# Every third expert tile transposed by DMA in slots of its own, and expert results stored from ScalarE's queue

## The diff under test

Tiles 2, 5, 8, ... 38 (13 of 39) are no longer transposed on TensorE and copied by ScalarE: a transposing DMA, issued by SyncE, writes `xgT` from `xg`. `xg` and `xgT` grow from three slots to four; tiles turned by TensorE use slots 0 and 1, those turned by DMA slots 2 and 3. A transposing DMA waits for the gather of its tile and for the product that last read its slot of `xgT`. The stores of the results are issued by ScalarE after each relu. The load of the first output weights on SyncE's queue comes at tile 20 of its loop instead of 15.

```diff
--- before.py
+++ after.py
@@ -160,8 +160,8 @@
         kvr = hi_part(30720, 1024 * RING_KV).rearrange("p (r n) -> p r n", r=RING_KV)
 
         be = hi_part(0, 8192, F32).rearrange("p (e d) -> p e d", e=NE)
-        xgT = hi_part(16384, 3072).rearrange("p (r s k c) -> p r s k c", r=RING, s=2, k=KT)
-        xg = hi_part(20480, 3072).rearrange("p (r n) -> p r n", r=RING)
+        xgT = hi_part(16384, 4096).rearrange("p (r s k c) -> p r s k c", r=4, s=2, k=KT)
+        xg = hi_part(20480, 4096).rearrange("p (r n) -> p r n", r=4)
         hot_row = hi_part(24576, 4096).rearrange("p (j c) -> p j c", j=TOP * NT)
         y = hi_part(24576, 3072, F32).rearrange("p (r d) -> p r d", r=RING)
 
@@ -271,8 +271,9 @@
         hot_done, hot_used = sem("hot_done"), sem("hot_used")
         source_ready, routed = sem("source_ready"), sem("routed")
         we_hi, we_ready = sem("we_hi"), sem("we_ready")
-        xg_loaded = [sem(f"xg_loaded{i}") for i in range(RING)]
+        xg_loaded = [sem(f"xg_loaded{i}") for i in range(4)]
         xg_filled, xgT_done = sem("xg_filled"), sem("xgT_done")
+        xgT_turned = [sem(f"xgT_turned{i}") for i in range(2)]
         y_filled, y_out, relu_done = sem("y_filled"), sem("y_out"), sem("relu_done")
         y_stored = [sem(f"y_stored{i}") for i in range(RING)]
         yg_loaded = [sem(f"yg_loaded{i}") for i in range(RING)]
@@ -316,6 +317,19 @@
 
         HI_AT, LOW_AT, TURN_AT, COPY_AT, ROW_AT = ({f: t for b in range(1, B) for f, t in tile_at(first, b).items()}
                                                   for first in (3, 4, 5, 6, 5))
+
+        def by_dma(i):
+
+            return i % 3 == 2
+
+        def tile_slot(i):
+            return 2 + i // 3 % 2 if by_dma(i) else i % 3
+
+        def use_of_slot(i):
+            return i // 6 if by_dma(i) else i // 3
+
+        def turned_before(i):
+            return i - i // 3
 
         def q_turn(n):
 
@@ -428,10 +442,14 @@
             for it in range(2):
                 load_k(it)
                 load_v(it)
-            for i in range(NS):
-                sp.wait_ge(relu_done, i + 1)
-                sp.dma_start(yrows[i * P:(i + 1) * P, :], y[:, i % RING, :]).then_inc(y_stored[i % RING], 16)
-                if i == 15:
+            for i in range(2, NS, 3):
+                slot = tile_slot(i)
+                sp.wait_ge(xg_loaded[slot], 16 * (use_of_slot(i) + 1))
+                if use_of_slot(i):
+                    sp.wait_ge(y_filled, i - 5)
+                sp.dma_start(xgT[:, slot].rearrange("p s k c -> p (s k) c"), xg[:, slot],
+                             transpose=True).then_inc(xgT_turned[slot - 2], 16)
+                if i == 20:
                     sp.wait_ge(wq_ready, R)
                     load_group_o(0)
 
@@ -547,11 +565,13 @@
             for i in range(4):
                 pool.wait_ge(xrow_stored[i], 16 * NT // 4)
             for i in range(NS):
-                if i >= RING:
-                    pool.wait_ge(xg_filled, i - RING + 1)
-                pool.indirect_dma_start(out=xg[:, i % RING, :], out_offset=None, in_=xrows,
+                if use_of_slot(i) and by_dma(i):
+                    pool.wait_ge(xgT_turned[tile_slot(i) - 2], 16 * use_of_slot(i))
+                elif use_of_slot(i):
+                    pool.wait_ge(xg_filled, turned_before(i - 2))
+                pool.indirect_dma_start(out=xg[:, tile_slot(i), :], out_offset=None, in_=xrows,
                                         in_offset=bass.IndirectOffsetOnAxis(ap=source[:, i:i + 1], axis=0)
-                                        ).then_inc(xg_loaded[i % RING], 16)
+                                        ).then_inc(xg_loaded[tile_slot(i)], 16)
 
 
             pool.wait_ge(y_filled, NS)
@@ -689,12 +709,12 @@
                                scale=cscale[:, WE[e]:WE[e] + 1]).then_inc(we_hi, 1)
 
             def copy_xg(i):
-                act.wait_ge(xg_filled, i + 1)
+                act.wait_ge(xg_filled, turned_before(i + 1))
                 if i == 0:
                     act.wait_ge(we_ready, NE - 1)
                 if i >= RING:
                     act.wait_ge(y_filled, i - RING + 1)
-                act.activation(xgT[:, i % RING], xbank[i % RING].rearrange("p (s k c) -> p s k c", s=2, k=KT),
+                act.activation(xgT[:, tile_slot(i)], xbank[i % RING].rearrange("p (s k c) -> p s k c", s=2, k=KT),
                                ACT.Copy).then_inc(xgT_done, 1)
 
             deviations(0)
@@ -734,6 +754,8 @@
             def relu(i):
                 act.wait_ge(y_out, i + 1)
                 act.activation(y[:, i % RING, :], y[:, i % RING, :], ACT.Relu, scale=0.5).then_inc(relu_done, 1)
+                act.wait_ge(relu_done, i + 1)
+                act.dma_start(yrows[i * P:(i + 1) * P, :], y[:, i % RING, :]).then_inc(y_stored[i % RING], 16)
 
             def group_q_hi(g, r):
                 act.wait_ge(a_scaled, for_q(g) + 1)
@@ -755,7 +777,7 @@
                                scale=cscale[:, WO[g]:WO[g] + 1]).then_inc(wo_hi, 1)
 
             for i in range(NS):
-                if i + 2 < NS:
+                if i + 2 < NS and not by_dma(i + 2):
                     copy_xg(i + 2)
                 relu(i)
                 if i in (10, 11, 12, 13):
@@ -1336,14 +1358,14 @@
             GATES_AT = {9: 0, 10: 2, 11: 4, 12: 6, 19: 8, 20: 10, 26: 12, 27: 14}
 
             def slot_rows(i):
-                pe.wait_ge(xg_loaded[i % RING], 16 * (i // RING + 1))
+                pe.wait_ge(xg_loaded[tile_slot(i)], 16 * (use_of_slot(i) + 1))
                 if i == 0:
                     pe.wait_ge(routed, 1)
                     pe.wait_ge(source_ready, 1)
                 if i >= RING:
-                    pe.wait_ge(xgT_done, i - RING + 1)
+                    pe.wait_ge(xgT_done, turned_before(i - RING + 1))
                 for c in range(2 * KT):
-                    ins = pe.transpose(xbank[i % RING][:, c * P:(c + 1) * P], xg[:, i % RING, c * P:(c + 1) * P],
+                    ins = pe.transpose(xbank[i % RING][:, c * P:(c + 1) * P], xg[:, tile_slot(i), c * P:(c + 1) * P],
                                        ident[:, :])
                 ins.then_inc(xg_filled, 1)
 
@@ -1398,15 +1420,18 @@
                     pe.wait_ge(kv_ready, FILLS_KV - KVB + i + 1)
                 if i >= RING:
                     pe.wait_ge(y_out, i - RING + 1)
-                pe.wait_ge(xgT_done, i + 1)
+                if by_dma(i):
+                    pe.wait_ge(xgT_turned[tile_slot(i) - 2], 16 * (use_of_slot(i) + 1))
+                else:
+                    pe.wait_ge(xgT_done, turned_before(i + 1))
                 products(ybank[k][:, :],
-                         [(lambda a, c=c: xgT[:, k, a, c, :],
+                         [(lambda a, c=c: xgT[:, tile_slot(i), a, c, :],
                            lambda b, c=c: we[:, bass.ds(e, 1), b, c * D:(c + 1) * D]) for c in range(KT)]
                          ).then_inc(y_filled, 1)
 
             for i in range(NS):
                 expert_product(i)
-                if i + 2 < NS:
+                if i + 2 < NS and not by_dma(i + 2):
                     slot_rows(i + 2)
                 if i == 4:
                     spread_turn(for_q(0), few)
```

## What the kernel has to compute

```python
x = L0_attn_hidden_states              # 4 x 512 x 512, float32
xn = layernorm(x)
# attention: q = xn @ w_q, k = xn @ w_k, v = xn @ w_v, softmax(causal(q k^T / sqrt(128))) @ v @ w_o
# experts:
logits = xn @ W_gate + b_gate          # 8 experts
_, top_idx = top_k(logits, 2)
y_all = relu(einsum('bsd,edh->bseh', xn, W_e) + b_e)
y = take_along_axis(y_all, top_idx[..., None], axis=2).mean(axis=2)
return x + attention(xn) + y
```

## Baseline

| | before |
|---|---|
| time, median of 3 runs | 1385.75 us |
| time of the profiled execution | 1383.34 us |
| its span | 1381.5 us |
| TensorE (PE) busy | 1357.0 us, 98% |
| VectorE (DVE) busy | 966.0 us, 70% |
| ScalarE (ACT) busy | 860.1 us, 62% |
| GpSimd (POOL) busy | 339.3 us, 25% |
| granted TensorE clock | 1.00 in all 40 slices |
| PE busy, 205 to 225 us | 18.96 of 20.00 us |
| PE busy, 225 to 305 us | 80.00 of 80.00 us |

### Profiler output for the unedited kernel

One profiled execution on the slowest core, in us unless ns is written; L12 is line 12 of the kernel. 1 busy time (PEld: TensorE's weight loads), 2 busy tenths in 40 slices (PEclk: granted clock), 3 DMA queues, 4 the chain that ended last, 5 costly groups with the idle time before them and its releaser, 6 DMA issues.

```text
span 1381.5 us, 22105 instructions
## 1 busy us (share of the span) xinstructions
PE 1357.0 (98%) x7463; PEld 667.0 (48%) x7463; DVE 966.0 (70%) x2686; ACT 860.1 (62%) x2063; POOL 339.3 (25%) x305
## 2 busy tenths in 40 slices
PE   5999999999999999999999999999999999999998
PEld 2554445554444444444444444444444444445443
DVE  7678633334777777877769777777777777777674
ACT  4562535555766767666666667666667676767673
POOL 2155613321062303530216203241303030303000
PEclk9999999999999999999999999999999999999999
DMA  7885356651668565865657554657454555555557
GB/s 228 270 288 183 100 163 211 204 171 48 129 132 169 103 125 118 162 137 96 137 98 175 102 123 92 152 100 153 93 122 92 122 101 129 100 122 97 103 106 198
DMA packets 396112, 191.79 MB, mean 139 GB/s; under 512 B 337185, under 2 KB 353569, under 8 KB 395873
## 3 DMA queue, kind: packets, MB, share of 16 engines
q1 hardware_dynamic: 390320, 171.76, 54.1%
q0 software_dynamic: 5680, 18.62, 5.1%
HBM read 71.06 MB, written 35.39 MB: 77 GB/s over the span
## 4 chain that ended last, share of the span: by engine, by line
PE 91%; DVE 4%; DMA 3%; ACT 1%; issue 0%; SPq 0%; DVEq 0%
PE gen L1257 31%; PE sco L1257 23%; PE outb L1257 15%; PE att L1257 14%; PE sco L1286 4%; DMA low_half<-low_half 2%; PE gen L1286 1%; DVE high_half L1173 1%; DVE low_half L1213 1%; PE att L1346 1%; ACT high_half L773 1%; DMA yrows<-high_half 1%; PE att L1302 0%; PE outb L1346 0%; DVE bn L866 0%
## 5 line engine op out<-in xcount | busy, mean ns | idle before, releaser
L773 ACT ACTIVATE high_half<-high_half,negmax,score_scale 128x160 f32<-128x160 f32 (+15 forms) x512 | 307.6, 602 | 222.8 <-DVE negmax L1179 222.2
L1173 DVE CUSTOM_DVE_ANT_0 high_half<-sco,causal 128x160 f32<-128x160 f32 (+15 forms) x512 | 197.7, 438 | 236.2 <-PE sco L1257 236.2
L801 ACT ACTIVATE low_half<-high_half,rinv 128x160 f16<-128x160 f32 (+15 forms) x512 | 224.2, 510 | 59.7 <-DVE rinv L1222 57.5
L511 POOL TENSOR_SCALAR high_half<-high_half,cscale 128x512 f32<-128x512 f32 x64 | 100.8, 1574 | 640.5 <-ACT high_half L745 339.9
L1213 DVE SCALAR_TENSOR_TENSOR low_half<-high_half,rinv,low_half 128x160 f16<-128x160 f32 (+15 forms) x512 | 254.6, 558 | 2.1 <-ACT low_half L801 2.1
L1257 PE MATMUL gen<-xt,high_half 128*128 128x512 f16 x1116 | 255.9, 379 | 0.0
L1257 PE MATMUL gen<-high_half,low_half 128*128 128x512 f16 x1020 | 233.9, 379 | 0.0
L1257 PE MATMUL att<-low_half,high_half 128*128 128x512 f16 x960 | 228.1, 379 | 3.5 <-DMA low_half<-low_half 3.5
L1257 PE MATMUL sco<-high_half,low_half 128*128 128x32 f16 (+15 forms) x1536 | 200.7, 279 | 1.0 <-DVE rowmax L1173 1.0
L1257 PEld LDWEIGHTS gen<-xt,high_half 128*128 128x128 f16 x1116 | 108.1, 98 | 118.8
L1257 PEld LDWEIGHTS gen<-high_half,low_half 128*128 128x128 f16 x1020 | 99.8, 98 | 120.4
(11 more groups left out here) (152 smaller groups left out, 1375.5 us busy)
## 6 DMA issues: line engine op xcount, KB each, us to landing
yrows<-high_half SPq DMA_DIRECT2D x39, 256.0 KB, 2.9
vrows<-high_half SPq DMA_DIRECT2D x32, 256.0 KB, 3.5
krows<-high_half SPq DMA_DIRECT2D x32, 256.0 KB, 2.2
high_half<-in_L_attn_w_q_dram SPq DMA_DIRECT2D x8, 1024.0 KB, 6.2
high_half<-krows SPq DMA_DIRECT2D x32, 256.0 KB, 3.2
high_half<-vrows SPq DMA_DIRECT2D x32, 256.0 KB, 3.5
high_half<-in_L_attn_w_o_dram SPq DMA_DIRECT2D x8, 1024.0 KB, 6.2
low_half<-in_L_ffn_W_e_dram SPq DMA_DIRECT2D x6, 1024.0 KB, 7.9
```

The lines of the kernel that those rows point to most:

```text
L511: pool.tensor_scalar(src, src, cscale[:, col:col + 1], None, ALU.mult).then_inc(pool_chain, 1)
L773: last = act.activation(row, row, ACT.Exp, bias=negmax[:, i, c:c + 1], scale=score_scale[:, (it // B) % 2:(it // B) % 2 + 1], accum_out=ro ...
L801: last = act.activation(ps_split[i][:, HI, c, 0:w], pr[i][:, at:at + w], ACT.Copy, scale=rinv[:, i, c:c + 1])
L1173: ins = dve.tensor_tensor_reduce(pr[i][:, a:a + w], sco[score_bank(f)][:, at:at + w], causal[:, S - w:S], 1.0, LOWEST, ALU.add, ALU.max, r ...
```

## Expected

The prediction took TensorE to bound the kernel in the expert stage. A 9.6 us standstill less 5.9 us of transposes and 1.4 us behind the first store gave +2.3 us, or 1388 us, between 1381 and 1396.

## On the chip

New time over old: 1.0094, so slower.

| | before | after |
|---|---|---|
| median time | 1385.86 us | 1397.99 us |
| ratio, 95% interval | | 1.0094 (1.0074 to 1.0113) |
| time of the profiled execution | 1383.34 us | 1398.07 us |
| its span | 1381.5 us | 1396.3 us |
| first expert product to first query product | 198.75 to 318.02: 119.3 us | 198.20 to 327.08: 128.9 us |

The change makes the kernel 12.1 us slower, 0.9%. The last row is read from the starts of two groups in the timeline and is the length of the expert stage. That stage alone is 9.6 us longer.

A forecast was written before the change was run, and what follows sets the result against it.

The forecast's parts named there:

- TensorE bounds the stage, and a turn of a tile costs it 0.45 us: Expert stage: a tile every 3.04 us with nothing waiting; 13 tiles' transposes at 0.45 us leave TensorE, 5.9 us removed.
- The standstill at the start: Start of expert stage: TensorE waits once, about 9.6 us, for tile 2's transposing DMA, expected at about 214 behind loads.
- The clock: Expert stage, slow side: the clock could fall while TensorE stands still; no size or separate chance given.
- The load of the output weights: SyncE's queue in the expert stage: the prediction does not mention this load and gives it no term.
- The later transposes have many tiles of lead and are hidden: Expert stage after tile 2: transposing DMAs of tiles 5, 8 and so on cost TensorE no wait.
- The first store on a busy queue cost 1.4 us, which goes: Start of expert stage: the first store behind 2 MB of loads held VectorE 2.53 us; TensorE regains some 1.4 us.
- The sum: Whole kernel: 9.6 - 5.9 - 1.4 = +2.3 us, or 1388 us; chance 0.19 for slower by over 0.5%.

## Afterwards

### Why the prediction was wrong

The forecast was 1388 us, between 1381 and 1396, with 0.74 for no change beyond 0.5%. Measured were 1397.99 us, 0.9% slower.

The main cause is that the changed kernel's waits on DMAs stop TensorE twice in the expert stage: 9.3 us for the transposing DMA of tile 2, issued behind 2 MB of loads, and 3.3 us behind the late load of the output weights, with 2.05 and 1.7 us more because the products behind each ran at the lower clock. That is 16.4 us against some 6.6 us gained. With the transposing DMAs of tiles 2 and 5 issued ahead of the loads, and K and V loaded late, the kernel took 1387.00 us and its expert stage was 10.2 us shorter; with the steps on the output weights three tiles later as well, it took 1382.84 us (ratio 0.9981, 0.9966 to 0.9996), and the stage was 114.0 us against 119.3 before the change. So taking the thirteen transposes off TensorE does shorten the stage, and the place of DMAs on the queues turned that into a loss. In the time of the whole kernel no gain of theirs is shown: with the stores alone moved and every tile turned by TensorE, it was as fast (1382.81 us, ratio 0.9970, 0.9952 to 0.9987), with a stage of 118.6 us. The transposing DMAs without the moved stores were not tried.

Point by point:

- **TensorE bounds the stage, and a turn of a tile costs it 0.45 us.** Right. Three tiles took 8.69 us instead of 9.12, 0.43 us for the turn that went.
- **The standstill at the start.** Right in its mechanism and size. The prediction had TensorE wait once, for the transposing DMA of tile 2 behind the loads. Foreseen were the issue at 205.3, the landing at about 214 and 9.6 us of waiting; the trace has 204.91, 213.1 and 9.31 us.
- **The clock.** Missed as a term: it was named as a risk and given no price. The granted clock was 0.69 between 210 and 222 us, the twelve matmuls behind the wait took 4.64 us instead of 2.59, and two products behind the second wait 6.87 instead of 5.18. Together 3.7 us.
- **The load of the output weights.** This is the step that failed: its cost was put at nothing. The prediction went through what the change moves on SyncE's queue without this load, which moves from tile 15 of the loop to tile 20, while VectorE still asks for it after tile 18. The load needed 7.4 us to land before the change, over two tiles of 3.04 us. Issued at tile 15, at 250.92 us, it landed 0.2 us before VectorE's maximum began at 258.54; in the kernel with the stores alone moved, VectorE already waited 0.8 us for it. From tile 20, VectorE waited 3.04 us, and TensorE lost 3.3 + 1.7 = 5.0 us. The clock of the first product and this standstill are 7.1 us that were in no term. With them the sum would have come to some 1395 us, still inside the range; the last 2.9 us are small misses of the other terms and 2.5 us that no step accounts for.
- **The later transposes have many tiles of lead and are hidden.** They were, but by luck: after the wait for tile 2, TensorE came to tile 5 only at 224.45 us. With tile 2 turned by TensorE, tile 5's DMA took 11.6 us and TensorE waited 3.4 us; with tile 2's DMA put ahead of the loads, tile 5's took 13.3 us and the wait was 5.8 us. And with the output weights loaded at tile 17, tile 20 waited 3.2 us: its gather took 8.8 us beside the load, and its transposing DMA 6.9 us more.
- **The first store on a busy queue cost 1.4 us, which goes.** Half right. VectorE's wait for it went, also with the stores alone moved, but the mask for the query weights behind it kept 0.4 us of it; that half of the change alone made the kernel 3.6 us faster by the medians, of which 0.7 us lie in the traced stage.
- **The sum.** With the terms as measured, 9.3 + 2.05 + 3.3 + 1.7 - 5.6 - 1.0 = +9.75 us, against 9.6 in the stage. The 2.5 us that are left of the 12.1 lie in the attention stage or in the spread of the runs; the attention stage was 5.7 us longer in the one trace after, but among eight traces it varies by 6 us whichever the change, so no cause is given for them.

How much of the delay behind the loads comes from the order on the queue and how much from the engines being shared stays open. That sharing alone can slow a DMA is suggested by the gather of tile 20 with the output weights loaded at tile 17: it goes by another queue than the load and took 8.8 us, where the gathers of the kernel before took 3.8 us in the median and 6.8 at most. The Trainium skill, "DMA: Bandwidth & Descriptors", section "Issuing engines are not separate DMA queues", says that DMAs started by ScalarE, SyncE or GpSimd run on the same 16 DMA engines and interleave there; that a gather from GpSimd's queue took 8.8 us beside SyncE's load fits. The same page's section "Queues, rings and completion order" has each engine take the descriptors of a ring in their order; by that rule a transposing DMA behind 2 MB waits for them first, and the landings agree, 8.2 to 13.3 us right behind the loads and at most 6.8 us in the kernel with tiles 2 and 5 ahead of them and K and V late. The order alone doesn't give the spread from 8.2 to 13.3 us, as the loads ahead were the same 2 MB each time.

### What to carry to other kernels

When work goes from an engine to a DMA, its latency is no longer a constant: list every bulk load on the same queue or in the same stretch, and give the first such DMA a place ahead of them, and the second as well, since a fix of the first only shows the next. When a queue's loop is rewritten, compare each of its other items (here one load, issued five tiles later) with the moment at which its consumer asks for it. Price a standstill of TensorE above its own length: here 9.3 us cost 11.4.

### What the hardware showed that was not expected

- A transposing DMA of one tile (128 x 1024, float16) landed in 3.0 us at best, but in 8.2, 11.6 and 13.3 us right behind the same 2 MB of loads. The two longest are those in which TensorE stopped only near 214 us instead of 204, so that more gathers and stores ran beside them; that these made the difference was not tried by itself.
- The clock fell also in a wait as short as that at 271 us. TensorE had idle stretches of 2.4 and 0.7 us there, and then ran about eight matmuls at 0.43 us each. With tile 2 turned by TensorE, a single wait of 3.4 us cost 1.5 us in the product behind it. With tile 20 waiting 3.2 us (the output weights loaded at tile 17), the granted clock was 1.00 from 265 to 285 us and the next twelve matmuls took 2.60 us, no longer than usual. Why some of these gaps cost the clock and another didn't, these runs don't show.
